# A token tower on one core: new static order of the work, two gather buffers, three scatter buffers

### Which function is being tuned?

```python
# T = 64 sequences of 128 tokens, D = 192, 12 heads of 16, FF = 768, 8 experts of 512
x  = emb[tokens] + pos
w  = softmax(heads(x @ wq + bq) @ heads(x @ wk + bk).T / sqrt(16))
h1 = layer_norm(x + (w @ heads(x @ wv + bv)) @ wo + bo, gamma1, beta1)
h  = layer_norm(h1 + relu(h1 @ w1 + b1) @ w2 + b2, gamma2, beta2)

n  = layernorm(h)                       # energy attention
Q, K = n @ Wq.T, n @ Wk.T
attn = softmax(Q @ K.T * betas)
h  = h + (attn.T @ F1(K, Wq)) + (attn @ F2(Q, Wk))

f  = layernorm(h)                       # experts
p  = softmax(f @ router_w.T); top 2 of 8; balanced by the summed importance
h  = h + sum over the two of silu(f @ w1[e]) @ w2[e] * balanced
```

### What does the change do?

Every engine's list of stages gets a new order, and some stages another distance (`hs`, `st2`, `ag2`, `xn_` 3 to 2; `cst`, `chosen_`, `csum`, `place_`, `fill`, `placed_`, `lginv_`, `imp_` 6 to 5; `st3`, `ag3` 5 to 4; `req2`, `pada`, `padb` 4 to 3; the scatters 8 to 7; ScalarE's exponentials 0 to 1 and its copies of the second transposed probabilities 4 to 5), so that `SKEW` goes from 8 to 7. The PSUM banks are dealt out anew, and the waits that guard them follow. `xg` gets two buffers and `xs` three, which takes the wait on `scattered` out of `x2n`. What the stages compute is unchanged, but for the constant that numbers the rows in `xs`.

```diff
-SKEW = 8
+SKEW = 7
+XB = 3
...
-        xg = sb("xg", [P, D])
+        xg = sb("xg", [P, 2, D])
...
-        xs = sb("xs", [P, 2, W])
+        xs = sb("xs", [P, XB, W])
...
             def gather(t):
-                if t > 0:
-                    pool.wait_ge(res_ready, t)
-                pool.indirect_dma_start(xg[:], None, emb, bass.IndirectOffsetOnAxis(ap=idx_sb[:, t:t + 1], axis=0)
+                if t > 1:
+                    pool.wait_ge(res_ready, t - 1)
+                pool.indirect_dma_start(xg[:, t % 2, :], None, emb, bass.IndirectOffsetOnAxis(ap=idx_sb[:, t:t + 1], axis=0)
...
             def x2n(t):
                 dve.wait_ge(rt_ready[3], t + 1)
-                if t > 1:
-                    dve.wait_ge(scattered, 16 * K * (t - 1))
-                dve.tensor_scalar(xs[:, t % 2, 0:D], hrow(t), mv[3][:, 0:1], rt[3][:], ALU.subtract,
+                dve.tensor_scalar(xs[:, t % XB, 0:D], hrow(t), mv[3][:, 0:1], rt[3][:], ALU.subtract,
...
             def xT(t):
                 pe_.wait_ge(x_ready, t + 1)
-                if t > 2:
-                    pe_.wait_ge(z_ready, t - 2)
-                if t > 5:
-                    pe_.wait_ge(x2nT_ready, t - 5)
+                if t > 0:
+                    pe_.wait_ge(p0_ready, t)
...
             def s(t):
                 pe_.wait_ge(kbd_lo_ready, t + 1)
-                if t > 0:
-                    pe_.wait_ge(pT0_ready, t)
+                if t > 3:
+                    pe_.wait_ge(q1_ready, t - 3)
...
             def p2T1(t):
-                pe_.wait_ge(qn01_ready, t + 1)
+                pe_.wait_ge(y_ready, min(t + 4, T))
...
             def p2T2(t):
-                pe_.wait_ge(y_ready, min(t + 4, T))
+                pe_.wait_ge(oT_ready, min(t + 4, T))
                 pe_.wait_ge(qn2_ready, t + 1)
...
             def x2nT(t):
-                pe_.wait_ge(z_ready, min(t + 4, T))
+                pe_.wait_ge(v_ready, min(t + 6, T))
                 pe_.wait_ge(x2n_ready, t + 1)
```

More of the change, by code:

```diff
@@ L88, in tower_kernel @@
         ones_bf = sb("ones_bf", [P, P], BF16)
-        counts_sb = sb("counts_sb", [P, 2 * E + K + SPARE])
+        counts_sb = sb("counts_sb", [P, 2 * E + XB + SPARE])
         expert_no = counts_sb[:, 0:E]
         region_no = counts_sb[:, E:2 * E]
-        picked_no = counts_sb[:, 2 * E:2 * E + K]
-        spare_no = counts_sb[:, 2 * E + K:2 * E + K + SPARE]
+        picked_no = counts_sb[:, 2 * E:2 * E + XB]
+        spare_no = counts_sb[:, 2 * E + XB:2 * E + XB + SPARE]
         tile_no_sb = sb("tile_no_sb", [1, SLOTS])
@@ L189, in tower_kernel @@
         ps = ctx.enter_context(nc.psum_tensor("ps", [P, 8, 512], F32))
[L190 to L194, removed]
-        SB_CD = ps[:, 3:5:1, 0:2 * P]
[L196 to L213, removed]
+        SA = [ps[:, 1, :], ps[:, 2, :], ps[:, 5, 0:2 * P], ps[:, 6, 0:2 * P]]
+        SA_AB = ps[:, 1:3:1, :]
+        SA_CD = ps[:, 5:7:1, 0:2 * P]
+        SB = [ps[:, 5, :], ps[:, 6, :], ps[:, 3, 0:2 * P], ps[:, 4, 0:2 * P]]
+        SB_AB = ps[:, 5:7:1, :]
+        SB_CD = ps[:, 3:5:1, 0:2 * P]
+        XT = ps[:, 1, 0:2 * P]
+        QA = ps[:, 1, 0:2 * P]
+        KB = ps[:, 0, 0:P + D]
+        PT0 = ps[:, 6, :]
+        PT1 = ps[:, 5, :]
+        PT2 = ps[:, 3, :]
+        OO = ps[:, 3, 0:2 * P]
+        YY = ps[:, 0, 0:D]
+        H1T = ps[:, 2, 0:2 * P]
+        FA = ps[:, 4, 0:3 * P]
+        FB = ps[:, 7, 0:3 * P]
+        ZZ = ps[:, 7, 0:D]
+        XNT = ps[:, 4, 0:2 * P]
+        QA2 = ps[:, 2, 0:2 * P]
+        KB2 = ps[:, 4, 0:P]
+        TOK = ps[:, 2, 0:3 * P]
+        P2T0 = ps[:, 3, :]
+        P2T1 = ps[:, 0, :]
         P2T2 = ps[:, 3, :]
-        AA = ps[:, 2, 0:NG * P]
-        UU = ps[:, 0, 0:D]
+        AA = ps[:, 0, 0:NG * P]
+        UU = ps[:, 7, 0:D]
         X2T = ps[:, 0, 0:2 * P]
         LG = ps[:, 7, 0:E]
-        RANK = ps[:, 2, 0:E]
-        COUNT = ps[:, 2, E:2 * E]
+        RANK = ps[:, 0, 0:E]
+        COUNT = ps[:, 0, E:2 * E]
         IMP = ps[:, 0, 0:E]
@@ L473, in embed @@
                     pool.wait_ge(xT_ps, t)
[L474 removed]
+                pool.tensor_tensor(x[:], xg[:, t % 2, :], pe_sb[:], ALU.add).then_inc(x_ready, 1)
             def res(t):
@@ L494, in pow1 @@
             def pow1(t):
+                pool.wait_ge(mv_ready[1], t + 1)
                 pool.tensor_tensor(sd[1][:], mv[1][:, 1:2], half_sb[:], ALU.pow).then_inc(sd_ready[1], 1)
@@ L558, in body @@
                 at(i, 0, embed)
-                at(i, 8, sc1)
-                at(i, 0, res)
[L561 to L572, removed]
+                at(i, 2, pow0)
+                at(i, 3, pow1)
+                at(i, 4, spr20)
+                at(i, 7, sc1)
+                at(i, 1, norm2)
+                at(i, 2, h1b)
+                at(i, 7, sc0)
+                at(i, 3, eps2)
+                at(i, 6, ids)
+                at(i, 3, pow2)
+                at(i, 5, eps3)
+                at(i, 0, res)
+                at(i, 5, pow3)
+                at(i, 4, norq2)
             pool.wait_ge(zeros_ready, 3)
@@ L619, in qkv_full @@
                 pe_.wait_ge(xT_ready, t + 1)
-                if t > 0:
-                    pe_.wait_ge(v_ready, t)
-                if t > 4:
-                    pe_.wait_ge(aT_ready, t - 4)
+                if t > 5:
+                    pe_.wait_ge(filled_ready, t - 5)
                 lo, hi = xT_sb[:, 0:P], xT_sb[:, P:2 * P]
@@ L669, in pT2 @@
                 pe_.wait_ge(pn2_ready, t + 1)
-                if t > 3:
-                    pe_.wait_ge(padb_ready, t - 3)
+                if t > 2:
+                    pe_.wait_ge(q2_ready, t - 2)
                 transposed_heads(PT2, prob, 2).then_inc(pT2_ps, 1)
             def o(t):
-                pe_.wait_ge(pT1_ready, t + 1)
+                pe_.wait_ge(pT2_ready, t + 1)
                 for pairs in ((0, 1, 2, 3), (4, 5, 4, 5)):
@@ L684, in yy @@
             def yy(t):
+                pe_.wait_ge(v_ready, min(t + 2, T))
                 pe_.wait_ge(oT_ready, t + 1)
+                if t > 3:
+                    pe_.wait_ge(x2nT_ready, t - 3)
                 pe_.matmul(YY, oT[:, 0:P], wo_sb[:, 0:D], start=True, stop=False)
@@ L695, in ff1_full @@
                 pe_.wait_ge(h1T_ready, t + 1)
+                if t > 1:
+                    pe_.wait_ge(q2_ready, t - 1)
                 if t > 2:
@@ L721, in xnT @@
             def xnT(t):
-                pe_.wait_ge(v_ready, min(t + 4, T))
-                pe_.wait_ge(xn_ready, t + 1)
+                pe_.wait_ge(hida_ready, min(t + 2, T))
                 transposed_pair(XNT, xn).then_inc(xnT_ps, 1)
             def qk2_full(t):
+                pe_.wait_ge(p1_ready, min(t + 4, T))
                 pe_.wait_ge(xnT_ready, t + 1)
@@ L741, in tok @@
             def tok(t):
-                pe_.wait_ge(hida_ready, min(t + 3, T))
+                pe_.wait_ge(h1T_ready, min(t + 3, T))
                 pe_.transpose(TOK[:, 0:P], qk2a[:, 0, :], id_sb[:])
@@ L767, in a @@
             def a(t):
-                pe_.wait_ge(p2T2_ready, t + 1)
-                if t > 1:
-                    pe_.wait_ge(filled_ready, t - 1)
+                pe_.wait_ge(p2T1_ready, t + 1)
                 for c in range(NG):
@@ L784, in u @@
             def u(t):
-                pe_.wait_ge(h1T_ready, min(t + 4, T))
                 pe_.wait_ge(aT_ready, t + 1)
+                if t > 0:
+                    pe_.wait_ge(lg_ready, t)
                 for c in range(NG):
@@ L791, in x2nT, with lg @@
             def x2nT(t):
+                pe_.wait_ge(v_ready, min(t + 6, T))
+                pe_.wait_ge(x2n_ready, t + 1)
+                transposed_pair(X2T, xs[:, t % XB, :]).then_inc(x2nT_ps, 1)
+            def lg(t):
                 pe_.wait_ge(z_ready, min(t + 4, T))
-                pe_.wait_ge(x2n_ready, t + 1)
-                transposed_pair(X2T, xs[:, t % 2, :]).then_inc(x2nT_ps, 1)
-            def lg(t):
                 pe_.wait_ge(x2nT_ready, t + 1)
@@ L801, in rank @@
             def rank(t):
+                pe_.wait_ge(aT_ready, min(t + 2, T))
                 pe_.wait_ge(csum_ready, t + 1)
@@ L810, in body @@
                 at(i, 6, lg)
-                at(i, 4, qk2_rest)
+                at(i, 1, pT0)
+                at(i, 1, pT1)
                 at(i, 5, a)
@@ L814, in body @@
                 at(i, 2, h1T)
+                at(i, 6, rank)
+                at(i, 5, u)
                 at(i, 0, qkv_full)
-                at(i, 5, u)
+                at(i, 4, tok)
+                at(i, 1, pT2)
+                at(i, 2, ff1_full)
                 at(i, 0, qkv_rest)
-                at(i, 1, pT0)
-                at(i, 2, ff1_full)
-                at(i, 1, pT1)
                 at(i, 2, ff1_rest)
+                at(i, 1, o)
                 at(i, 0, s)
-                at(i, 1, o)
-                at(i, 4, tok)
+                at(i, 5, x2nT)
+                at(i, 3, xnT)
+                at(i, 4, p2T2)
                 at(i, 2, ff2)
```

(102 more changed lines are left out.)

28 lines of the change are left out of this document (12 added, 16 removed).

### What does the profiler show before the change?

The page is one execution under the profiler, slowest core; times in us unless marked ns, Lnnn a source line. Parts: engine busy times, 40 slices in busy tenths (PEclk is TensorE's granted clock), DMA queues, the critical chain, the costliest instruction groups (busy, mean ns, idle before and its releaser), DMA issues.

```text
span 1788.2 us, 52444 instructions
## 1 busy us (share of the span) xinstructions
PE 1660.1 (93%) x17554; PEld 1443.4 (81%) x17554; DVE 1354.7 (76%) x4649; ACT 1123.4 (63%) x4626; POOL 1069.8 (60%) x1313
## 2 busy tenths in 40 slices
PE   3899999999999999999999999998489999999997
PEld 2788888888888888888888888887378888888886
DVE  2788888888888888888888888887555555555554
ACT  2788888888888878888888788786222222222221
POOL 2456666666667666666666666665335555555555
PEclk8999999999999999999999999999689999999999
DMA  7000000000000000000010000000123333333333
GB/s 261 8 13 24 22 22 25 22 24 25 20 25 24 20 24 23 22 25 24 20 27 22 20 27 22 20 25 22 49 49 58 56 57 59 56 59 57 58 57 43
DMA packets 63811, 67.84 MB, mean 38 GB/s; under 512 B 9857, under 2 KB 59522, under 8 KB 63362
## 3 DMA queue, kind: packets, MB, share of 16 engines
q0 software_dynamic: 28800, 32.85, 11.2%
q1 hardware_dynamic: 34242, 32.05, 5.9%
q10 hardware_dynamic: 576, 0.41, 0.1%
HBM read 30.02 MB, written 35.27 MB: 37 GB/s over the span
## 4 chain that ended last, share of the span: by engine, by line
POOL 32%; DMA 23%; issue 21%; DVE 10%; PE 8%; POOLq 4%; ACT 1%; SPq 1%; DVEq 0%; ACTq 0%
DMA out<-prob,dest 13%; DMA regions<-xs,slot 8%; POOL h_ring L492 5%; POOL xs L524 4%; POOL regions L534 3%; POOLq L581 3%; POOL xg L467 3%; POOL sd L488 2%; POOL out L592 2%; POOL sd L495 2%; POOL ptick_sb L590 2%; POOL kb_lo L507 2%; POOL h_ring L479 2%; POOL x L474 2%; POOL rt L503 2%
## 5 line engine op out<-in xcount | busy, mean ns | idle before, releaser
L919 ACT ACTIVATE prob<-ps,nmax 128x128 f32<-128x128 f32 x1536 | 541.4, 385 | 37.9 <-DVE nmax L1114 37.3
L919 ACT ACTIVATION_READ_ACCUMULATOR prob<-ps,nmax 128x1 f32 x1536 | 346.0, 225 | 0.0
L1048 ACT ACTIVATE prob<-ps 128x512 f32<-128x512 f32 x136 | 81.2, 597 | 358.2 <-PE ps L867 358.2
L656 PE MATMUL ps<-id_sb,prob 128*128 128x128 f32 x1536 | 239.7, 281 | 28.5 <-DVE y L1142 12.9
L592 POOL DMA_INDIRECT out<-prob,dest x136 | 217.5, 1600 | 48.9 <-issue 47.0
L1114 DVE TENSOR_REDUCE nmax<-ps 128x4 f32<-128x512 f32 (+1 forms) x256 | 235.9, 947 | 11.5 <-PE ps L643 11.5
L656 PEld LDWEIGHTS ps<-id_sb,prob 128*128 128x128 f32 x1536 | 175.7, 143 | 69.1 <-issue 27.0
L863 PE MATMUL ps<-prob,w_now 128*128 128x128 f32 x1088 | 152.7, 284 | 23.6 <-DVE w_now L1439 21.4
L1125 DVE TENSOR_TENSOR prob<-prob,rsum 128x1024 f32<-128x1024 f32 x128 | 170.5, 1332 | 2.2
L863 PEld LDWEIGHTS ps<-prob,w_now 128*128 128x128 f32 x1088 | 136.5, 193 | 43.5 <-DVE w_now L1439 38.5
L590 POOL TENSOR_TENSOR ptick_sb<-half_sb 128x1 f32<-128x1 f32 x136 | 46.5, 342 | 184.7 <-DMA out<-prob,dest 112.5
(11 more groups left out here) (234 smaller groups left out, 4933.1 us busy)
## 6 DMA issues: line engine op xcount, KB each, us to landing
probT<-regions SPq DMA_DIRECT2D x136, 100.5 KB, 1.9
m_sb<-in_m SPq DMA_DIRECT2D x2, 3072.0 KB, 15.7
out<-h_ring SPq DMA_DIRECT2D x64, 96.0 KB, 1.6
out<-prob,dest POOLq DMA_INDIRECT x136
regions<-xs,slot POOLq DMA_INDIRECT x128, 2.6
w_sb<-in_w SPq DMA_DIRECT2D x2, 576.0 KB
xg<-in_emb,idx_sb POOLq DMA_INDIRECT x64, 3.4
regions<-zero_rows SPq DMA_DIRECT2D x1, 804.0 KB, 4.8
```

Source lines behind the costliest of these rows:

```text
L656: mm = pe_.transpose(dst[:, n * P:(n + 1) * P], src[:, 4 * part + n, :], id_sb[:])
L919: e = act.activation(dst[:, h, :], bank[:, n * P:(n + 1) * P], ACT.Exp, bias=nm[:, h:h + 1], accum_out=ls[:, h:h + 1])
```

### How fast was the old version?

| | before |
|---|---|
| time, median of 3 runs | 1788.43 us |
| time of the profiled execution | 1790.02 us |
| span of the profiled execution | 1788.2 us |
| TensorE busy (matmuls) | 1660.1 us, 93% |
| VectorE busy | 1354.7 us, 76% |
| ScalarE busy | 1123.4 us, 63% |
| GpSimd busy | 1069.8 us, 60% |

### Did it help?

Run time went down by 1.1%.

| | before | after |
|---|---|---|
| time, median | 1789.15 us (4 runs, 1786.49 to 1795.42) | 1769.18 us (4 runs, 1767.67 to 1770.84) |
| ratio, 95% interval | | 0.9887 [0.9864, 0.991] |
| time of the profiled execution | 1790.02 us | 1769.85 us |
| span of the profiled execution | 1788.2 us | 1767.8 us |
| TensorE, VectorE, ScalarE, GpSimd busy | 1660.1, 1354.7, 1123.4, 1069.8 us | 1636.9, 1355.4, 1126.4, 991.1 us |

The account below looks back on a forecast made before the run. The prediction took TensorE to bound the tower; 20 us from less idle time and 2 us from a shorter drain and adjacent half-height stages, expert part untouched, gave 1788 - 22 = 1766 us, range 1742 to 1800 us.

Parts of the forecast that it names:

- TensorE sets the pace: Steady tower: TensorE is busy 487.81 us of 500 us at full granted clock, ahead of VectorE and GpSimd.
- TensorE's idle time of 0.47 us a tile: Steady tower: 12.2 us of idle over 26 tiles; times 64 tiles, the upper bound of the gain, 30 us.
- the third buffer of `xs`: VectorE's `x2n` in the tower: removes the wait for scatters behind TensorE's idle time; expected gain 20 us.
- the drain: End of the tower: shorter by one iteration; together with `qkv_rest` beside `ff1_rest` it gives 2 us.
- The wait for the scatters: VectorE at `x2n`: waits 1.2 us a tile for scatters of two tiles back, then writes z, while TensorE idles.
- The gathered rows: GpSimd in the tower: its 63.4 us wait for gathered rows mostly stays and costs nothing directly, as GpSimd has room.
- other short waits: Tower: waits that appear once the scatter wait is gone, so only two thirds of the bound, 20 us, is gained.
- its bound: Tower: upper bound of the gain, 0.47 us x 64 tiles = 30 us.
- The half-height stages: TensorE's `qkv_rest` beside `ff1_rest`, two stages of half-height matmuls; with the shorter drain, 2 us.
- The way to the other side: Between `qkv_rest` and `s`: late VectorE stalls TensorE perhaps 0.9 us a tile, 1816 us; chance of slower 0.22.

### Why the prediction came out right, by another path than it said

Forecast were 1766 us and a gain of 22 us, measured 1769.2 us and 20 us.

**What bounds the tower.** The prediction said that TensorE sets the pace and everything else only matters through its waits. That held: with a last wait of TensorE taken away (GpSimd's multiplication `norm2` put behind its addition `h1b`, so that it no longer holds back VectorE's write of h) the kernel took 1739.3 us, and the steady period, 18.03 us, was within 0.03 us what the matmuls need from start to start.

**Where the gain comes from.** The main cause of the 20 us is the new static order of TensorE and VectorE: it packs TensorE's stages more closely and keeps VectorE's write of `xs` (`x2n`) clear of GpSimd's multiplications. With the order alone and the old buffers the kernel took 1773.1 us, 28.8 us less than the kernel before on the same chip (1801.9 us), and its steady period was 18.56 us, as good as the 18.55 us of the whole change. The prediction took TensorE's idle time of 0.47 us a tile as all there was to gain, and expected two thirds of it, 20 us, from the third buffer of `xs`. This step failed, in its sizes and its mechanism, and that the total came out is luck, by offsetting errors. TensorE's idle time in 500 us of the tower didn't fall (12.2 us before, 12.4 us after), yet the period fell by 0.50 us, and with the two stages of GpSimd exchanged by 1.02 us, over twice the 0.47 us that the prediction called all there was. The measured terms are 29.1 us gained in 56 periods and 9.8 us lost in the first seven, which the prediction didn't have at all. Of the 0.50 us a tile, about 0.3 us is by an estimate from the timelines less time between the same matmuls, some 16 us in 56 periods, for which the prediction had, with the drain, 2 us.

**The wait for the scatters.** The prediction blamed VectorE's wait of 1.2 us a tile for the landing of the scatters, after which it "then writes z". It passed over what stands between the two in its own rows: `x2n` itself, 1.24 us long in place of 0.38 to 0.50 us. The wait was there in the short periods of 18.77 us too. It cost 1 us where it let `x2n` start less than 0.14 us ahead of a multiplication on GpSimd, or behind its start, which made 15 of 52 periods long in the kernel before, and 26 of 52 in a trace on another chip, of the kernel before with one wait more in its first tiles. Put into the old order by themselves, the new buffers took 24 us off (1777.7 us against 1801.9 us) and left no long period (18.76 us on average), so the lever was real. But in the new order they do nothing in the steady tower: with the old buffers and the old wait put back, the period stayed at 18.56 us. So the long periods, 0.28 us of the 0.50 us a tile, go away by either half of the change, and the step from 18.76 to 18.55 us needs the order.

The Trainium skill, page "SBUF — State Buffer", section "Who interferes with whom", states a rule that fits this: VectorE and GpSimd share a pair of SBUF ports as an exclusive lock, and whoever comes second blocks until the other's instruction is done; of VectorE's operations it concerns those with two inputs in SBUF, against a GpSimd instruction that reads SBUF, and those in a mode that uses both pairs of ports, which `tensor_scalar`, the operation of `x2n`, can enter. The traces agree on the blocking: in each long period `x2n` ended 0.12 to 0.13 us behind GpSimd's second multiplication (658.31 + 1.24 = 659.55 us against 658.39 + 1.03 = 659.42 us). By the starts that the profile shows, `x2n` was often the first of the two, by up to 0.13 us, and had to wait all the same; in the case above GpSimd's first multiplication was still running (657.40 + 1.03 = 658.43 us). Whether `x2n` was in that mode no run shows.

**The gathered rows.** The prediction said that GpSimd's wait for them would stay and cost nothing directly. It did: 63.4 us before, 67.9 us after, in 500 us.

**The second collision.** The prediction allowed for "other short waits", a third of its bound, 10 us. There was one, and it was larger than what the third buffer was to save: GpSimd's multiplication `norm2` held back VectorE's write of h (`h1_`) or the comparison ahead of it (`chosen_`) by about 1 us in 61 of 64 tiles, and TensorE waited some 0.5 us for h. The new order brought it in, as before the write of h took 0.42 to 0.45 us in every tile. Exchanging two stages of GpSimd took 27 us off (1739.3 us with it, 1766.6 us for the change as it is, on two chips whose kernels before took 1801.9 and 1800.6 us).

**The half-height stages.** The prediction expected a small gain from putting two stages whose matmuls use 64 of TensorE's 128 rows side by side (`qkv_rest` and `ff1_rest`). That was right, and small by itself: these stages with the full hidden layer and the transposes that stood between them went from 3.99 to 3.85 us a tile. The Trainium skill, page "TensorEngine Tiling (Array Packing)", section "Key Properties", says that a change of the tiling mode, here from 64 rows to 128, drains TensorE; the trace agrees, as the half-height matmuls of the projections took 0.75 us to the start of the next stage where one of full height followed and 0.55 us where another group of half height did.

**The drain.** A shorter drain was expected; from the last tile's start to the end it was 593.6 us before and 593.0 us after, so it gave at most 0.7 us.

**The way to the other side.** The prediction feared that VectorE would be late with q and k, as only two stages of TensorE (`ff1_rest` and `o`) stand between the projections and the scores. It wasn't: the scores follow `o` at once in all but one of 50 steady tiles. In that one TensorE waited 1.2 us, and it is the one long period after the change.

**What stays open.** Why the first seven periods take longer in the new order. It was 9.8 us in the two traces of the change, but with the new buffers in the old order they took 117.9 us where the kernel before took 113.0 us, so that part of it may not be the order's. A wait for the exponentials at the transposition of x, put into the kernel before in its first tiles, cost 10.2 us, but for the most part in later periods than the change does; moving the projections ahead of the transposes in the first four iterations gained nothing (1768.7 us against 1766.6 us). A kernel after with another PSUM bank for x wasn't tried. Nor was TensorE's new order alone: its share of about 0.3 us a tile is an estimate from timelines, and backed only by the period of 18.03 us that was reached with it, below the 18.3 us or so that the old list would need without a wait.

### What carries over to other kernels?

Where TensorE seems busy at 97% in two versions, compare starts of the same stage from tile to tile, not busy shares: the list of stages can save time between the matmuls, and the periods show whether a delay comes in every tile or in some. Where periods of a static pipeline are of two kinds, look for an instruction of VectorE whose length has two kinds as well, and then for what GpSimd does at that moment; a wait that costs nothing by itself may be what pushes it there. A new order can bring in a collision as costly as the one that it removes: exchanging two stages on the engine with room, which undid this one, took 27 us off, about as much as the whole new order (29 us).

### What did the runs show of the hardware?

- An operation of VectorE that meets a multiplication of 128x512 on GpSimd takes 1.1 to 1.4 us in place of 0.17 to 0.50 us: `x2n` (one SBUF tensor with two scalar columns), `h1_` and `chosen_` (two SBUF tensors). A maximum from PSUM kept its 0.69 us, and the write of z, with one input in PSUM and one in SBUF, its 0.34 us, as it began 0.07 us behind such a multiplication.
- It works the other way too: GpSimd's power of one column (`pow0`) took 0.72 us before, and 1.57 us after, where it starts right behind VectorE's normalisation of eight heads (672.28 us, 1.23 us long). That cost the kernel nothing that the periods show.
- The kernel before differed by 0.7% between three measurements (1789, 1802, 1801 us), and the kernel after by 0.15% between two (1769.2, 1766.6 us). It fits that only the former hung on tenths of a microsecond in the landing of a scatter: a trace on the second chip, of the kernel before with one wait more in its first tiles, had 11 more long periods of 1 us each in 52, near the 12.7 us between the first two. The unchanged kernel before wasn't traced there, so this isn't shown.
